# Attention with the row maximum: queries on partitions, sums from the exponential, weights transposed by DMA inside SBUF

**Profile.** One profiled execution on the slowest core, in us unless ns is written; L12 is line 12 of the kernel. 1 busy time (PEld: TensorE's weight loads), 2 busy tenths in 40 slices (PEclk: granted clock), 3 DMA queues, 4 the chain that ended last, 5 costly groups with the idle time before them and its releaser, 6 DMA issues. The chain is left out here.

```text
span 4065.4 us, 46031 instructions; the slowest of 8 cores (4024.4 to 4065.4 us)
## 1 busy us (share of the span) xinstructions
PE 3362.2 (83%) x16256; PEld 1513.2 (37%) x16256; DVE 1405.9 (35%) x3075; ACT 930.5 (23%) x900; POOL 44.5 (1%) x37
## 2 busy tenths in 40 slices
PE   2327989989989959999999562999999999287899
PEld 1213444444444423333333231444444444133344
DVE  6643444444444411111111220555555555200000
ACT  6640000000000046666666110122221222000000
POOL 0000000000000000000000000000000000000000
PEclk9999999999999979999999876999999999688999
DMA  7768356364353371111110229477755561699994
GB/s 248 244 174 169 108 138 144 107 156 131 107 135 112 123 181 47 47 47 47 47 47 11 88 94 151 95 135 138 132 111 113 116 125 55 128 201 217 224 254 143
DMA packets 233150, 517.37 MB, mean 127 GB/s; under 512 B 17888, under 2 KB 130528, under 8 KB 218592
## 3 DMA queue, kind: packets, MB, share of 16 engines
q0 software_dynamic: 92688, 134.22, 22.9%
q1 hardware_dynamic: 60752, 296.28, 22.5%
q10 hardware_dynamic: 79488, 83.92, 5.9%
HBM read 552.11 MB, written 96.47 MB: 160 GB/s over the span
## 5 line engine op out<-in xcount | busy, mean ns | idle before, releaser
L482 ACT ACTIVATE expT<-psS 128x1024 bf16<-128x1024 f32 x512 | 520.5, 1023 | 237.5 <-PE psS L447 237.5
L858 PE MATMUL psY<-wds,hts 128*128 128x512 bf16 x2048 | 449.0, 383 | 118.6 <-DMA wds<-wd 118.6
L288 PE MATMUL psK<-wk_sb,p2lnT 128*128 128x512 bf16 x2048 | 468.3, 382 | 63.1 <-DMA p2lnT<-s_ln1T 62.8
L699 PE MATMUL psG<-wgs,l2t 128*128 128x512 bf16 x2048 | 453.9, 380 | 38.6 <-DMA wgs<-wg 37.9
L709 PE MATMUL psU<-wus,l2t 128*128 128x512 bf16 x2048 | 454.8, 380 | 27.2 <-DMA wus<-wu 27.2
L297 PE MATMUL psV<-wv_sb,p2lnT 128*128 128x512 bf16 x2048 | 462.9, 379 | 0.0
L463 PE MATMUL psSum<-expT,ones 128*128 128x512 bf16 x1024 | 304.3, 378 | 48.7 <-ACT expT L482 43.6
L492 DVE RECIPROCAL rs<-psSum 128x512 f32<-128x512 f32 x32 | 107.4, 3358 | 666.3 <-PE psSum L463 666.3
L858 PEld LDWEIGHTS psY<-wds,hts 128*128 128x128 bf16 x2048 | 201.6, 99 | 365.7 <-issue 128.5
L447 PE MATMUL psS<-Qp,Kp 128*128 128x512 bf16 x1024 | 301.1, 381 | 34.3 <-DMA Qp<-s_qT 34.3
L469 PE MATMUL psO<-expT,Vp 128*128 128x512 bf16 x1024 | 304.8, 379 | 0.0
(11 more groups left out here) (85 smaller groups left out, 2384.5 us busy)
## 6 DMA issues: line engine op xcount, KB each, us to landing
p2lnT<-s_ln1T SPq DMA_DIRECT2D x128, 512.0 KB, 3.4
hts<-s_hT SPq DMA_DIRECT2D x32, 2048.0 KB, 13.1
xin<-x SPq DMA_DIRECT2D x32, 1024.0 KB, 9.2
l2t<-s_ln2T SPq DMA_DIRECT2D x64, 512.0 KB, 3.7
wgs<-wg POOLq DMA_DIRECT2D x8, 4096.0 KB, 42.2
wus<-wu POOLq DMA_DIRECT2D x8, 4096.0 KB, 73.3
wds<-wd POOLq DMA_DIRECT2D x4, 8192.0 KB, 115.5
s_ln1T<-lnT ACTq DMA_DIRECT2D x32, 512.0 KB, 8.9
```

Source lines behind the costliest of these rows:

```text
L288: m = t.matmul(psK[n % 2][:, :], lnT[n % 2][:, hc * 128:(hc + 1) * 128], w[:, hc * 512:(hc + 1) * 512], start=(hc == 0), stop=(hc == NHC - 1))
L482: a.activation(out=expT[n % 4][:, :], in_=psS[n % 2][:, :], func=AF.Exp, scale=float(ESC)).then_inc(exped, 1)
L699: m = t.matmul(psG[n % 2][:, half * 512:(half + 1) * 512], l2t[n % 2][:, hc * 128:(hc + 1) * 128], wgs[ig % 2][:, hc * 1024 + half * 512:h ...
L858: m = t.matmul(psY[j % 2][:, :], hts[j % 3][:, ic * 128:(ic + 1) * 128], wds[oc % 2][:, ic * 512:(ic + 1) * 512], start=(ic == 0), stop=(i ...
```

**Starting point.**

- time, median of 3 runs: 4068.34 us
- lowest and highest of them: 4062.29 and 4355.48 us
- time of the profiled execution: 4066.91 us
- span of its slowest core: 4065.4 us
- spans of its cores: 4024.4 to 4065.4 us
- TensorE busy: 3362.2 us (83%)
- VectorE busy: 1405.9 us (35%)
- ScalarE busy: 930.5 us (23%)
- attention: first and last start of the exponential: 1464.5 and 2221.4 us
- TensorE's granted clock, 1428 to 2230 us: 0.97

**Reference program.**

```python
scores = jnp.einsum('bqhd,bkhd->bhqk', xq, xk) / jnp.sqrt(jnp.asarray(hd, dtype=x.dtype))
probs = jax.nn.softmax(scores, axis=-1)
out = jnp.einsum('bhqk,bkhd->bqhd', probs, xv).reshape(b, s, d)
return out @ wo.T
```

**Change tried.** It rewrites the attention stage. Scores are now made with 128 queries on partitions and 512 keys a matmul. VectorE scales them, copies them to SBUF as float32 and takes the maximum of each row as it does so; the negated maximum of the four pieces is the bias of ScalarE's exponential, which also gives the sums of its two halves. SyncE issues transposing DMAs inside SBUF that bring the bfloat16 weights to keys on partitions; TensorE multiplies them, as the stationary side, with the values into a tile with queries on partitions; VectorE scales that by the reciprocal of the sum, and another transposing DMA for each head puts it into O_T. The matmuls against ones are gone. Buffers for keys, values and queries are single, and ScalarE's queue issues their loads once the previous pair of heads is done. The weighted sums of a unit (128 queries of one head) are issued two units after its scores, within a pair of heads.

```diff
--- before.py
+++ after.py
@@ -385,6 +385,7 @@
 
 def phase_attention(nc, stack, d, const, O_T, wo):
 
+
     sc = contextlib.ExitStack()
 
     def sem(name):
@@ -396,20 +397,27 @@
     def ps(name, cols):
         return sc.enter_context(nc.psum_tensor(name, [128, cols], F32))
 
-    Kp = [sb(f"Kp{i}", 2 * S) for i in range(2)]
-    Vp = [sb(f"Vp{i}", NT * 256) for i in range(2)]
-    Qp = [sb(f"Qp{i}", 2 * QR) for i in range(2)]
-    expT = [sb(f"expT{i}", 1024) for i in range(4)]
-    rs = sb("rs", 512, F32)
-    psS = [ps(f"psS{i}", 1024) for i in range(2)]
-    psSum = [ps(f"psSum{i}", 512) for i in range(2)]
+    Kp = [sb(f"Kp{i}", 2 * S) for i in range(1)]
+    Vp = [sb(f"Vp{i}", NT * 256) for i in range(1)]
+    Qp = [sb(f"Qp{i}", 2 * QR) for i in range(1)]
+    row = [sb(f"row{i}", S, F32) for i in range(2)]
+    P = [sb(f"P{i}", S // 2) for i in range(3)]
+    PT = [sb(f"PT{i}", S) for i in range(3)]
+    On = [sb(f"On{i}", QR) for i in range(2)]
+    top, neg = sb("top", 16, F32), sb("neg", 4, F32)
+    tot, inv = sb("tot", 8, F32), sb("inv", 8, F32)
+    psS = [ps(f"psS{i}", 1024) for i in range(3)]
     psO = [ps(f"psO{i}", 512) for i in range(2)]
 
-    pair_in = [sem(f"p3_pair{i}") for i in range(2)]
-    s_done, sum_done, o_done, e_used = sem("p3_s"), sem("p3_sum"), sem("p3_o"), sem("p3_eu")
-    exped, inverted, scaled = sem("p3_e"), sem("p3_r"), sem("p3_n")
+    pair_in = sem("p3_pair")
+    s_done, o_done = sem("p3_s"), sem("p3_o")
+    exped = sem("p3_e")
+    copied, negated, summed, inverted, scaled = (sem(f"p3_{n}") for n in ("c", "ng", "su", "iv", "n"))
+    turned = [sem(f"p3_t{i}") for i in range(3)]
+    o_turned = [sem(f"p3_ot{i}") for i in range(2)]
     wo_in = const["wo_in"]
-    NB = 2 * H
+    NU = H * NQT
+    LAG = 2
 
     with nc.Block() as block:
 
@@ -418,82 +426,133 @@
             p.dma_start(out=wo[:, :].rearrange("p (hc c) -> p hc c", c=D),
                         in_=d["woT"].rearrange("(hc p) d -> p hc d", p=128)).then_inc(wo_in, 16)
 
+        @block.scalar
+        def _(a):
+            def load_pair(pr):
+                if pr:
+                    a.wait_ge(o_done, 16 * pr)
+                a.dma_start(out=Kp[0][:, 0:S], in_=d["s_kT"][2 * pr, :, :]).then_inc(pair_in, 16)
+                a.dma_start(out=Kp[0][:, S:2 * S], in_=d["s_kT"][2 * pr + 1, :, :]).then_inc(pair_in, 16)
+                a.dma_start(out=Vp[0][:, :].rearrange("p (kc c) -> p kc c", c=256),
+                            in_=d["s_v"][pr, :, :, :]).then_inc(pair_in, 16)
+                a.dma_start(out=Qp[0][:, 0:QR], in_=d["s_qT"][2 * pr, :, :]).then_inc(pair_in, 16)
+                a.dma_start(out=Qp[0][:, QR:2 * QR], in_=d["s_qT"][2 * pr + 1, :, :]).then_inc(pair_in, 16)
+
+            for u in range(NU):
+                if u % 16 == 0:
+                    load_pair(u // 16)
+                a.wait_ge(negated, u + 1)
+                if u >= 4:
+                    a.wait_ge(summed, u - 3)
+                for half in range(2):
+                    n = 2 * u + half
+                    if n >= 3:
+                        a.wait_ge(turned[n % 3], 16 * (n // 3))
+                    a.activation(out=P[n % 3][:, :], in_=row[u % 2][:, half * 2048:(half + 1) * 2048],
+                                 func=AF.Exp, bias=neg[:, u % 4:u % 4 + 1],
+                                 accum_out=tot[:, 2 * (u % 4) + half:2 * (u % 4) + half + 1]).then_inc(exped, 1)
+
         @block.sync
         def _(sp):
-            for pr in range(H // 2):
-                s = pr % 2
-                if pr >= 2:
-                    sp.wait_ge(scaled, 4 * (pr - 1))
-                sp.dma_start(out=Kp[s][:, 0:S], in_=d["s_kT"][2 * pr, :, :]).then_inc(pair_in[s], 16)
-                sp.dma_start(out=Kp[s][:, S:2 * S], in_=d["s_kT"][2 * pr + 1, :, :]).then_inc(pair_in[s], 16)
-                sp.dma_start(out=Vp[s][:, :].rearrange("p (kc c) -> p kc c", c=256),
-                             in_=d["s_v"][pr, :, :, :]).then_inc(pair_in[s], 16)
-                sp.dma_start(out=Qp[s][:, 0:QR], in_=d["s_qT"][2 * pr, :, :]).then_inc(pair_in[s], 16)
-                sp.dma_start(out=Qp[s][:, QR:2 * QR], in_=d["s_qT"][2 * pr + 1, :, :]).then_inc(pair_in[s], 16)
+            def turn_out(h):
+                sp.wait_ge(scaled, 8 * (h + 1))
+                sp.dma_start_transpose(
+                    out=O_T[:, h * QR:(h + 1) * QR].rearrange("p (c q) -> p c q", q=128),
+                    in_=On[h % 2][:, :]).then_inc(o_turned[h % 2], 16)
+
+            for u in range(NU):
+                for half in range(2):
+                    n = 2 * u + half
+                    sp.wait_ge(exped, n + 1)
+                    if half == 0 and u >= 3:
+                        sp.wait_ge(o_done, u - 2)
+                    sp.dma_start_transpose(
+                        out=PT[u % 3][:, half * 2048:(half + 1) * 2048].rearrange("p (c q) -> p c q", q=128),
+                        in_=P[n % 3][:, :]).then_inc(turned[n % 3], 16)
+                if u % 8 == 4 and u > 8:
+                    turn_out(u // 8 - 1)
+            turn_out(H - 1)
+            sp.wait_ge(o_turned[0], 16 * (H // 2))
+            sp.wait_ge(o_turned[1], 16 * (H // 2))
 
         @block.tensor
         def _(t):
-            for b in range(NB):
-                h, qt = divmod(b, 2)
-                pr, hh = divmod(h, 2)
-                s, o = pr % 2, b % 2
-
-                def scores(kp):
-                    n = 16 * b + kp
-                    if n >= 2:
-                        t.wait_ge(exped, n - 1)
-                    for half in range(2):
-                        kc = 2 * kp + half
-                        m = t.matmul(psS[kp % 2][:, half * 512:(half + 1) * 512],
-                                     Kp[s][:, hh * S + kc * 128:hh * S + (kc + 1) * 128],
-                                     Qp[s][:, hh * QR + qt * 512:hh * QR + (qt + 1) * 512],
-                                     start=True, stop=True)
-                    m.then_inc(s_done, 1)
-
-                if b % 4 == 0:
-                    t.wait_ge(pair_in[s], 80 * (pr // 2 + 1))
-                scores(0)
-                scores(1)
-                for kp in range(16):
-                    e = expT[kp % 4]
-                    t.wait_ge(exped, 16 * b + kp + 1)
-                    if kp == 0 and b >= 2:
-                        t.wait_ge(scaled, b - 1)
-                    for half in range(2):
-                        m = t.matmul(psSum[o][:, :], const["ones"][:, :], e[:, half * 512:(half + 1) * 512],
-                                     start=(kp == 0 and half == 0), stop=(kp == 15 and half == 1))
-                    if kp == 15:
-                        m.then_inc(sum_done, 1)
-                    for half in range(2):
-                        kc = 2 * kp + half
-                        m = t.matmul(psO[o][:, :], Vp[s][:, kc * 256 + hh * 128:kc * 256 + (hh + 1) * 128],
-                                     e[:, half * 512:(half + 1) * 512],
-                                     start=(kp == 0 and half == 0), stop=(kp == 15 and half == 1))
-                    m.then_inc(e_used, 1)
-                    if kp + 2 < 16:
-                        scores(kp + 2)
-
-        @block.scalar
-        def _(a):
-            for n in range(16 * NB):
-                a.wait_ge(s_done, n + 1)
-                if n >= 4:
-                    a.wait_ge(e_used, n - 3)
-                a.activation(out=expT[n % 4][:, :], in_=psS[n % 2][:, :], func=AF.Exp,
-                             scale=float(ESC)).then_inc(exped, 1)
+            def scores(u, j):
+                h, qt = divmod(u, NQT)
+                hh = h % 2
+                n = 4 * u + j
+                if u % 16 == 0 and j == 0:
+                    t.wait_ge(pair_in, 80 * (h // 2 + 1))
+                if n >= 3:
+                    t.wait_ge(copied, n - 2)
+                for half in range(2):
+                    k0 = hh * S + j * 1024 + half * 512
+                    m = t.matmul(psS[n % 3][:, half * 512:(half + 1) * 512],
+                                 Qp[0][:, hh * QR + qt * 128:hh * QR + (qt + 1) * 128],
+                                 Kp[0][:, k0:k0 + 512], start=True, stop=True)
+                m.then_inc(s_done, 1)
+
+            def weighted(u, j):
+                hh = (u // NQT) % 2
+                if j == 0 and u >= 2:
+                    t.wait_ge(scaled, u - 1)
+                if j % 2 == 0:
+                    n = 2 * u + j // 2
+                    t.wait_ge(turned[n % 3], 16 * (n // 3 + 1))
+                for kc in range(8 * j, 8 * j + 8):
+                    m = t.matmul(psO[u % 2][:, 0:128], PT[u % 3][:, kc * 128:(kc + 1) * 128],
+                                 Vp[0][:, kc * 256 + hh * 128:kc * 256 + (hh + 1) * 128],
+                                 start=(kc == 0), stop=(kc == 31))
+                if j == 3:
+                    m.then_inc(o_done, 1)
+
+            for pr in range(H // 2):
```

(53 more changed lines are left out.)

**Effect.** Change in run time: +8.1%.

The new kernel is slower: its time is 1.0806 times that of the kernel before (95% interval 1.0765 to 1.0848). In some executions, whatever the kernel, the cores of one half of the chip show a lower granted clock and take longer, and the ratios and times compared here leave those cores out. The profiled execution has a span of 4386.6 us on its slowest core against 4065.4 us, 321 us more.

The account below looks back on a forecast made before the run. VectorE, ScalarE, TensorE and the transposing DMA were taken as close: 858 us for 128 units plus 260 us of gaps, about 1120 against 757. 4068 + 363 = 4431 us, raised to 4470 for the transpose; range 4300 to 4900.

Parts of the forecast that it names:

- 6.7 us for each of 128 units: Attention stage: VectorE, ScalarE, TensorE and the transposing DMA are close and TensorE's order holds scores; 6.7 us a unit, 858 us.
- seven gaps of 37 us: Between pairs of heads: the pipeline drains, 12 us, then loads 4.5 MB alone, 25 us; seven gaps give 260 us.
- the surcharge of 0.9 us: Attention, per unit: 6.7 us taken against VectorE's 5.8, for four close engines and TensorE's order holding scores behind a transpose.
- VectorE's floor: Attention, per unit: four PSUM passes at 1221 ns, 4.9 us, plus 0.9 for small operations; 5.8 us, 740 us for 128 units.
- doing almost nothing: Attention stage of the kernel before: VectorE does almost nothing, while TensorE is the limit at 757 us.
- ScalarE was given 4.6 us a unit: Attention, per unit: two ScalarE passes of 2048, 2092 ns and an accumulator read of 186 each, 4.6 us.
- 3.2 us were forecast for the 32 narrow matmuls: Attention, per unit on TensorE: 32 narrow matmuls behind 96 ns weight loads, 3.2 us; with 2.0 us of scores, 5.2 us.
- The extra 40 us for the transpose: Total time: raised from 4431 to 4470 us, because the transpose can only be slower than a plain copy.

**Why the prediction was nearly right, and which of its terms were off.**

The prediction said 4470 us in a range of 4300 to 4900, with a sum of 4431 us: an attention stage of 1120 us, with 6.7 us for each of 128 units (128 queries of one head) and seven gaps of 37 us between pairs of heads. Measured was 1.0806 times the time before (1.0765 to 1.0848), near 4396 us, with a stage of 1082 us. **The cause of the slowdown is not the new arithmetic but how it is fed.** VectorE's work, its pass over the scores above all, became the floor of the stage and needs 5.75 us a unit: with the loads made once, no drain between pairs and the weights not transposed, the stage took 743 us and the kernel 4064 us, level with the 763 us stage of the kernel before, which TensorE set. The stage gained 319 us and stood at 1082 us, 339 us above that floor. With the loads made once and no drain it took 903 us, with three units of slack besides 774 us, and without the transposes of the weights 743 us (that last with two units of slack). So 179 us are the boundaries between pairs, 129 us are transposes that come late, and most of the last 31 us is one wait at the start.

- **The boundaries between pairs of heads, 179 us.** With one buffer for keys, values and queries the pipeline must empty before the load may start. The timeline shows some 28.5 us without a pass of VectorE over the scores, seven times, 198 us in all. With the loads made once and no drain the kernel took 4201 us. The gap was forecast as 37 us, 25 of load and 12 of drain. The drain was 11.6 us and right; the load with the first scores was 16.9, so the term was 8.5 us too large, 60 us over seven by the timeline and 81 us by the kernel without gaps. The prediction leaned on the first load of the kernel before, which kept TensorE waiting 34.3 us and shared the DMA engines with an 8 MB weight load. The kernel after has both cases: TensorE waited 36.2 us for its first load, beside that weight load, and 15.8 us at a later boundary.

- **Transposes that come late, 117 to 129 us.** TensorE issues in order, and the weighted sums of a unit stand two units behind its scores. Copy, exponential and transpose (a landing of 4.7 us) of a unit take longer than the slack, TensorE waits, and with it the scores that VectorE needs. In one pair VectorE's first pass starts at 1888.66 us and the first weighted sums at 1900.58, 11.9 us later, of which TensorE waited 3.34; two units of VectorE are 10.1 to 11.5 us. With three units of slack instead of two, the span fell from 4386.6 to 4269.2 us and VectorE's waits inside the pairs vanished. The prediction named this order as a reason for its 6.7 us a unit, where 6.6 was measured; but the surcharge of 0.9 us over VectorE's 5.8 was a guess that no row carried, so the closeness of that term is luck.

- **The first transposes, some 25 us, had no term.** The transposes issued first, at 1468.9 us, landed after up to 27.8 us instead of 4.7, and VectorE stood still for 27.3 us. The 8 MB load of the output projection's weights, issued at 1427.8, landed at 1495.6, just ahead of them. Three units of slack left 23.1 us of this wait, and without transposes of the weights it was gone. That the weight load is what held them is read from these times; no run moved it. In the prediction's total this missing term hid part of what the gaps were too large.

- **VectorE's floor was right in its size.** 1221 ns was taken from an operation of the same shape on PSUM, and the pass took 1221. The unit was forecast at 5.8 us, 4.9 for four passes and 0.9 for the rest, and took 5.73 to 5.8: passes start 1.14 us apart, so four are 4.6 us, and the small operations are 1.1 to 1.2. The Trainium skill, in "VectorE: DVE Perf Modes", the section on the TRN2 errata, gives (N + 151) / 0.96 ns for a float32 tensor_tensor of N elements, an estimate of 1224 ns for 1024; the trace agrees within 3 ns for this reducing pass as well. In the kernel before, where the prediction has VectorE doing almost nothing, it was busy 130 us of the stage, which changes nothing in the sum.

- **TensorE and ScalarE were taken too slow.** ScalarE was given 4.6 us a unit and needed 4.0, as one pass starts 2.0 us behind the other and its accumulator read overlaps the next. For TensorE 3.2 us were forecast for the 32 narrow matmuls of a unit, a weight load of about 100 ns each, and 2.0 for the scores. In the trace, at a granted clock of 1.00, eight of them follow each other in 0.45 us and two score matmuls in 0.43:

```profile
1906.72 0.61 PE L503 MATMUL psO<-Vp,PT 128*128 128x128 bf16 x8
1907.17 0.59 PE L490 MATMUL psS<-Kp,Qp 128*128 128x512 bf16 x2
1907.60 0.61 PE L503 MATMUL psO<-Vp,PT 128*128 128x128 bf16 x8
```

  Four such rounds are 3.5 us a unit and not 5.2. It cost nothing in the sum, since VectorE was above both. At the lower clock the trace has another rate, which the last paragraph of this part comes to.

- **The extra 40 us for the transpose failed.** The prediction went from 4431 to 4470 because a transpose "can only be slower than a plain copy" that lands 1 MB in 7.0 us. A landing is not a rate. With VectorE's pass cut to a quarter and three units of slack, 16 transposes of half a megabyte were issued in 42.4 us, 5.3 us for a unit's 1 MB; with full passes, three units of slack and no boundaries they held VectorE back only at the start of the stage, and the kernel took 1.0034 times the time before. The Trainium skill ("DMA: Bandwidth & Descriptors", latency and other measured facts) gives an effective 261 GB/s for a transposing DMA whose middle dimension isn't contiguous, and about 350 to 400 where it is. Here the stream ran at 198 GB/s (0.52 MB in 2.65 us), slower than either, and the measurement decides.

One rival looked strong in the profile after: that the transposes are at their limit, with the DMA engines busy 0.84 to 0.90 of the time inside the pairs. Cutting VectorE's pass to a quarter, and leaving two units of slack, gave 4323 us only, as if they were. It takes the kernel with three units of slack to see that they weren't: the same transposes then went at 5.75 us a unit with VectorE's full pass. The limit is real, at 5.3 us a unit for the weights and 5.5 with the output's transposes, but it is the next one down.

Still open is how much of the lateness is TensorE's clock. Its mean granted clock over the stage was 0.78 in the kernel after, 0.85 with three units of slack, 0.86 with the loads made once and no drain, 0.97 with both, and 0.99 without the transposes of the weights. In the lower stretches of the kernel after, several of which begin within a few us of a wait for a transpose, a round of eight and two matmuls takes 1.7 us in place of 0.9:

```profile
1900.58 1.01 PE L503 MATMUL psO<-Vp,PT 128*128 128x128 bf16 x8 [3.34 <-DMA PT<-P]
1901.38 1.06 PE L490 MATMUL psS<-Kp,Qp 128*128 128x512 bf16 x2
1902.23 1.06 PE L503 MATMUL psO<-Vp,PT 128*128 128x128 bf16 x8
1903.09 1.06 PE L490 MATMUL psS<-Kp,Qp 128*128 128x512 bf16 x2
```

The granted clock from 1901 to 1905 us is 0.50, the lower of its two levels, 1.2 GHz. Four such rounds are 6.8 us a unit, more than VectorE's 5.75. Of the 109 us that VectorE waited for scores inside the pairs, 78 us came right behind a wait of TensorE for a transpose, and 30 us in rounds at the lower clock without one. Waits and clock go together in these runs, and none holds one of them fixed.

**What to carry to other kernels.**

Cost a new pipeline by its slowest engine first, then ask separate questions: what else is moving when its first transfers are issued, what stands still at each reload if a buffer is single, and whether the slack between making a tile and using it, in an in-order engine, covers the whole chain of copy, exponential and transfer. A high busy share of the DMA engines (0.84 to 0.90 here) and a long wait on a transfer look the same for a transfer that is late and for one that is at its limit; one more unit of slack tells them apart. A rate is read from transfers that follow each other, not from the time that one takes to land.

**What the runs showed of the hardware that was not expected.**

The transposing DMA inside SBUF costs two things that a row of plain loads doesn't show: it runs in small packets (567264 packets under 512 B in the kernel after, 17888 before), and one issue holds SyncE's queue for a median of 2.4 us. Half a megabyte lands in 4.7 us but another can follow every 2.65 us. In the 42.4 us with 16 transposes back to back both the queue and the DMA engines were busy nearly all the time; which of the two sets the 2.65 us no run shows. And a maximum that VectorE takes with its copy cost nothing that the trace shows: the pass takes 1221 ns, as does a multiplication of the same shape without one, its 0.08 us read overlaps the pass, and passes start 1.14 us apart.
